# The tail of a graph and memory network: roots on GpSimd, Silu on ScalarE, chains in phase, the last steps in halves

### What does this kernel compute?

```python
def step(h, _):
    h = h + 0.01 * jnp.tanh(h)
    h = h * jax.nn.sigmoid(h)
    h = _layernorm(h, ln_w, ln_b)          # (h - mu) * rsqrt(var + EPS) * w + bias
    h = jnp.einsum('bsc,dc->bsd', h, W) + b
    return (h, None)
x, _ = jax.lax.scan(step, x, None, length=30)
```

### Which lines change?

The nine root instructions of the tail's chains become two on GpSimd: add EPS, then raise to the power -0.5. The gate is one ScalarE activation, Silu, in place of a tanh and a VectorE multiply, in the part behind the attention pieces; in the 12 steps beside the pieces the gate stays as it was. The engines' programs take both chains through the same phase, one after the other. Chain 1's last 12 steps are done as chains 2 and 3, each with two of the four tiles, with PSUM banks of their own. The values' types and the steps' mathematics stay the same.

```diff
+        power = sb("power", [P, TILES])
+        BASE = (ITERS * LASTF, 0, -SPLIT, -SPLIT)
+        INPUT = ((ITERS + 1) * LASTF + 1, 1, -SPLIT, -SPLIT)
...
+        HH, H1, SG = ([w, *(v[:, t, :] for t in TS[1:])] for w, v in ((hh[:], h2h), (h1[:], h21), (sg[:], h2s)))
+        HT = (hT[:], h2T, h2T[:, 0:HALF * P], h2T[:, HALF * P:S])
+        PSF = (psH, psH2, psH2[:, 0:HALF * P], bank[3][:, 0:HALF * P])
+        WIDTH, LO = (TILES, TILES, HALF, HALF), (0, 2 * TILES, 2 * TILES, 2 * TILES + HALF)
...
@@ gpsimd, behind the gathers
+            linked(gp.memset(power[:], -0.5))
+
+            def root(c, i, eps=EPS):
+                lo, w = LO[c], WIDTH[c]
+                gp.wait_ge(var_ready[c], rooted(c, i))
+                linked(gp.tensor_scalar(va[:, lo:lo + w], mv[:, lo:lo + w, 1], eps, None, ALU.add))
+                gp.tensor_tensor(ya[:, lo:lo + w], va[:, lo:lo + w], power[:, 0:w], ALU.pow).then_inc(root_ready[c], 1)
+
+            for i in range(OVERLAP):
+                root(0, i, 4 * EPS)
+            for i in range(SPLIT):
+                root(0, OVERLAP + i)
+                root(1, i)
+            for i in range(SPLIT, ITERS):
+                root(2, i)
+                root(3, i)
...
@@ tensor (the steps beside the attention pieces are as before)
-            for i in range(ITERS):
-                if OVERLAP + i < ITERS:
-                    step_T(0, OVERLAP + i)
-                    step_y(0, OVERLAP + i)
+            for i in range(SPLIT):
+                step_T(0, OVERLAP + i)
                 step_T(1, i)
+                step_y(0, OVERLAP + i)
                 step_y(1, i)
+            for i in range(SPLIT, ITERS):
+                step_T(2, i)
+                step_T(3, i)
+                step_y(2, i)
+                step_y(3, i)
...
@@ scalar
+            def step_silu(c, i):
+                act.wait_ge(CHAINS[c][1], BASE[c] + i + 1)
+                act.activation(H1[c], H1[c], ACT.Silu).then_inc(CHAINS[c][3], 1)
...
-            step_tanh(0, OVERLAP)
-            for i in range(ITERS):
+            for i in range(SPLIT):
                 k = OVERLAP + i
-                if k < ITERS:
-                    step_gate(0, k)
+                step_tanh(0, k)
                 step_tanh(1, i)
-                if k < ITERS:
-                    step_copy(0, k)
-                step_gate(1, i)
-                if k + 1 < ITERS:
-                    step_tanh(0, k + 1)
+                step_silu(0, k)
+                step_silu(1, i)
+                step_copy(0, k)
                 step_copy(1, i)
+            for i in range(SPLIT, ITERS):
+                for phase in (step_tanh, step_silu, step_copy):
+                    phase(2, i)
+                    phase(3, i)
...
@@ vector, step_norm
-                for one in rsqrt_steps(mv[:, lo:lo + TILES, 1], 4 * EPS, lo, TILES):
-                    done[c] = put(one())
-                    need(done[c])
...
@@ vector, step_out
+                dve.wait_ge(root_ready[c], rooted(c, i))
...
+            for i in range(SPLIT):
                 k = OVERLAP + i
                 restart()
-                if k < ITERS:
-                    step_add(0, k)
-                if i:
-                    step_out(1, i - 1)
-                if k < ITERS:
-                    step_norm(0, k)
+                step_add(0, k)
                 step_add(1, i)
-                if k < ITERS:
-                    step_out(0, k)
...
+                step_norm(0, k)
                 step_norm(1, i)
-            step_out(1, ITERS - 1)
...
+                step_out(0, k)
+                step_out(1, i)
...
+            for i in range(SPLIT, ITERS):
+                restart()
+                for phase in (step_add, step_norm, step_out):
+                    phase(2, i)
+                    phase(3, i)
```

More of the change, by code:

```diff
@@ L41 @@
 LASTB, LASTF = NB - 1, NB - 2
+PIECES = SLOTS + 4
+OVERLAP = PIECES // 3
+SPLIT = ITERS - OVERLAP
 FIRST, LAST = 3, NB - 1
@@ L251, in build @@
         CHAINS = ((th_ready, h1_ready, sg_ready, h2_ready, h2t_ready, h2tsb_ready, y_ready, f_ready),
[L252 to L255, removed]
+                  *(tuple(sem(n + c) for n in ("tanh_ready", "h1_ready", "tanh_half_ready", "h2_ready", "h2T_ready",
+                                               "h2Tcopy_ready", "y_ready", "h_ready")) for c in "234"))
+        BASE = (ITERS * LASTF, 0, -SPLIT, -SPLIT)
+        INPUT = ((ITERS + 1) * LASTF + 1, 1, -SPLIT, -SPLIT)
+        var_ready = [sem(f"variances{c}_ready") for c in range(4)]
+        root_ready = [sem(f"norm_factors{c}_ready") for c in range(4)]
+        root_chain = sem("gpsimd_chain")
         block = ctx.enter_context(nc.Block())
@@ L317, in build, with rooted, given @@
         PREP = (bank[3], bank[4], bank[5], bank[7])
-        HH, H1, SG = (hh[:], h2h), (h1[:], h21), (sg[:], h2s)
-        HT, PSF = (hT[:], h2T), (psH, psH2)
+        WIDE, HALF = slice(0, TILES), TILES // 2
+        TS = (WIDE, WIDE, slice(0, HALF), slice(HALF, TILES))
+        HH, H1, SG = ([w, *(v[:, t, :] for t in TS[1:])] for w, v in ((hh[:], h2h), (h1[:], h21), (sg[:], h2s)))
+        HT = (hT[:], h2T, h2T[:, 0:HALF * P], h2T[:, HALF * P:S])
+        PSF = (psH, psH2, psH2[:, 0:HALF * P], bank[3][:, 0:HALF * P])
+        WIDTH, LO = (TILES, TILES, HALF, HALF), (0, 2 * TILES, 2 * TILES, 2 * TILES + HALF)
         RDONE = [H * t + AHEAD for t in range(TILES)]
-        PIECES = SLOTS + 4
-        OVERLAP = PIECES // 3
+        def rooted(c, i):
+            return i + 1 - (SPLIT if c >= 2 else 0)
+        def given(c, i):
+            return (CHAINS[1][7], INPUT[1] + i) if c >= 2 and i == SPLIT else (CHAINS[c][7], INPUT[c] + i)
         def rows(t):
@@ L440, in _, with linked @@
                                               ).then_inc(gathered[i], 16)
+            links = [0]
+            def linked(ins):
+                links[0] += 1
+                ins.then_inc(root_chain, 1)
+                gp.wait_ge(root_chain, links[0])
+            linked(gp.memset(power[:], -0.5))
[12 more added lines that the diff above has]
+                root(3, i)
         @block.tensor
@@ L685, in step_T @@
                 pe.wait_ge(CHAINS[c][3], BASE[c] + i + 1)
-                transposes(PSF[c], rows(H1[c]), CHAINS[c][4])
+                transposes(PSF[c], rows(H1[c]), CHAINS[c][4], WIDTH[c])
             def step_y(c, i):
                 pe.wait_ge(CHAINS[c][5], BASE[c] + i + 1)
-                for t in range(TILES):
+                for t in range(WIDTH[c]):
                     last = pe.matmul(PSF[c][:, part(t)], HT[c][:, part(t)], wf[:], start=True, stop=True)
@@ L876, in step_tanh @@
             def step_tanh(c, i):
-                act.wait_ge(CHAINS[c][7], INPUT[c] + i)
+                act.wait_ge(*given(c, i))
                 act.activation(SG[c], HH[c] if i else hn[:], ACT.Tanh).then_inc(CHAINS[c][0], 1)
+            def step_silu(c, i):
+                act.wait_ge(CHAINS[c][1], BASE[c] + i + 1)
+                act.activation(H1[c], H1[c], ACT.Silu).then_inc(CHAINS[c][3], 1)
             def step_gate(c, i):
@@ L1240, in _ @@
             periods(dve, slot)
-            done = [0, 0]
             def step_add(c, i):
@@ L1247, in step_add, with step_gate @@
                                          op1=ALU.add).then_inc(CHAINS[c][1], 1)
-            def step_norm(c, i):
-                lo = 2 * TILES * c
+            def step_gate(c, i):
                 dve.wait_ge(CHAINS[c][2], BASE[c] + i + 1)
@@ L1254, in step_norm @@
                                          op1=ALU.mult).then_inc(CHAINS[c][3], 1)
+            def step_norm(c, i):
+                lo, w = LO[c], WIDTH[c]
                 dve.wait_ge(CHAINS[c][3], BASE[c] + i + 1)
-                for t in range(TILES):
+                for t in range(w):
                     a = put(dve.bn_stats(stats[:, lo + t, :], H1[c][:, t, :]))
                 need(a)
-                for t in range(TILES):
-                    a = put(dve.bn_aggr(mv[:, lo + t, :], stats[:, lo + t, :]))
-                need(a)
-                for one in rsqrt_steps(mv[:, lo:lo + TILES, 1], 4 * EPS, lo, TILES):
-                    done[c] = put(one())
-                    need(done[c])
+                for t in range(w):
+                    a = dve.bn_aggr(mv[:, lo + t, :], stats[:, lo + t, :])
+                a.then_inc(var_ready[c], 1)
             def step_out(c, i):
-                lo = 2 * TILES * c
+                lo = LO[c]
                 dve.wait_ge(CHAINS[c][6], BASE[c] + i + 1)
-                for t in range(TILES):
+                dve.wait_ge(root_ready[c], rooted(c, i))
+                for t in range(WIDTH[c]):
                     last = dve.scalar_tensor_tensor(out=HH[c][:, t, :], in0=PSF[c][:, part(t)], scalar=ya[:, lo + t:lo + t + 1],
@@ L1295, in _ @@
                 burst(1, 1, i)
-                (step_add, step_norm, step_out)[i % 3](0, i // 3)
+                if i % 3 == 0:
+                    step_add(0, i // 3)
```

(35 more changed lines are left out.)

### Where does the old version spend its time?

One profiled execution on the slowest core, in us unless ns is written; L12 is line 12 of the kernel. 1 busy time (PEld: TensorE's weight loads), 2 busy tenths in 40 slices (PEclk: granted clock), 3 DMA queues, 4 the chain that ended last, 5 costly groups with the idle time before them and its releaser, 6 DMA issues.

```text
span 10950.8 us, 208267 instructions
## 1 busy us (share of the span) xinstructions
PE 9230.5 (84%) x63844; PEld 7946.2 (73%) x63844; DVE 8428.9 (77%) x40726; ACT 6101.6 (56%) x19220; POOL 7860.7 (72%) x8259
## 2 busy tenths in 40 slices
PE   7778888888888888888888888888888888888774
PEld 5667777777777777777777777777777777777653
DVE  5556678788787878878787887878888787887778
ACT  3445555555555555655555565555556555555542
POOL 5777777777777777777777777777777777777700
PEclk8888899999999999999999999999999999999975
DMA  3333333333333333333333333333333333333300
GB/s 95 110 109 108 112 109 108 110 109 111 107 111 110 107 111 109 109 109 111 109 108 111 109 109 109 110 108 110 111 107 111 109 109 110 109 109 106 106 12 2
DMA packets 441874, 1136.60 MB, mean 104 GB/s; under 512 B 134864, under 2 KB 162000, under 8 KB 440656
## 3 DMA queue, kind: packets, MB, share of 16 engines
q0 software_dynamic: 393216, 1074.27, 34.4%
q1 hardware_dynamic: 47568, 49.04, 1.5%
HBM read 1118.57 MB, written 4.19 MB: 103 GB/s over the span
## 4 chain that ended last, share of the span: by engine, by line
POOL 70%; issue 24%; PE 3%; DVE 2%; ACT 1%; POOLq 0%; DVEq 0%; ACTq 0%; DMA 0%
POOL G L438 70%; PE bank L691 1%; PE bank L446 1%; PE bank L485 0%; DVE G L1270 0%; PE bank L490 0%; DVE hh L1270 0%; DVE G L1253 0%; DVE h L1253 0%; DVE stats L1257 0%; POOLq L436 0%; DVE pr L1015 0%; DVE nm L1017 0%; DVE h L1246 0%; PE bank L571 0%
## 5 line engine op out<-in xcount | busy, mean ns | idle before, releaser
L438 POOL DMA_INDIRECT G<-in_table,row x8192 | 7852.8, 959 | 2555.4 <-issue 2494.8
L571 PE MATMUL bank<-dg,G 128*128 128x128 f32 x16384 | 3484.4, 297 | 541.6 <-issue 435.4
L573 PE MATMUL bank<-G,dg 128*128 128x128 f32 x16384 | 3425.0, 294 | 0.0
L571 PEld LDWEIGHTS bank<-dg,G 128*128 128x128 f32 x16384 | 2763.7, 212 | 684.1 <-issue 553.0
L573 PEld LDWEIGHTS bank<-G,dg 128*128 128x128 f32 x16384 | 2751.5, 211 | 0.0
L799 ACT ACTIVATE dg<-ident,wt 128x128 f32<-128x128 f32 x8192 | 2497.1, 399 | 0.0
L794 ACT ACTIVATE prT<-bank 128x512 f32<-128x512 f32 x1494 | 754.9, 538 | 1509.6 <-PE bank L446 1509.4
L485 PE MATMUL bank<-kT,qz 128*128 128x512 f32 x2048 | 1072.1, 606 | 58.2 <-ACT qz L785 38.8
L490 PE MATMUL bank<-vv,prT 128*128 128x16 f32 x8192 | 1004.7, 263 | 44.3 <-ACT prT L794 44.3
L490 PEld LDWEIGHTS bank<-vv,prT 128*128 128x128 f32 x8192 | 968.4, 193 | 90.9 <-ACT prT L794 69.2
L653 PE MATMUL bank<-VV,prT 128*128 128x128 f32 x2560 | 472.4, 321 | 519.1 <-ACT prT L794 519.1
(11 more groups left out here) (216 smaller groups left out, 15368.8 us busy)
## 6 DMA issues: line engine op xcount, KB each, us to landing
G<-in_table,row POOLq DMA_INDIRECT x8192
adjA<-in_adj SPq DMA_DIRECT2D x64, 256.0 KB, 3.0
adjB<-in_adj SPq DMA_DIRECT2D x64, 256.0 KB, 2.8
xin<-in_x SPq DMA_DIRECT2D x16, 256.0 KB, 4.0
x<-in_x SPq DMA_DIRECT2D x16, 256.0 KB
out_y<-xo SPq DMA_DIRECT2D x15, 256.0 KB, 2.6
G<-in_pkq SPq DMA_DIRECT2D x1, 512.0 KB, 7.1
G<-in_pkk SPq DMA_DIRECT2D x1, 512.0 KB, 8.3
```

The lines of the kernel that those rows point to most:

```text
L438: gp.indirect_dma_start(out=G[i][:, j, :], out_offset=None, in_=a["table"][:, :], in_offset=bass.IndirectOffsetOnAxis(ap=row[i][:, j:j + 1 ...
L571: pe.matmul(psK, G[i][:, j, 0:D], dg[:, j, :], start=j == 0, stop=j == TOPK - 1, skip_group_check=True)
L573: last = pe.matmul(psV, dg[:, j, :], G[i][:, j, D:2 * D], start=False, stop=j == TOPK - 1, skip_group_check=True)
```

### What were the times without the change?

| | |
|---|---|
| time, median of 3 | 10942.81 us (10942.49 to 10943.92) |
| the profiled execution | 10952.5 us, span 10950.8 us |
| last gather by GpSimd | before 10450 us |
| two chains in turn | 18 steps, about 10651 to 10856 us |
| one chain alone | 12 steps, to the end |

### What was predicted before the run?

The prediction took the last batch's final steps, a serial chain from tanh to output, to bound the kernel. Its terms, 65 + 42 + 14 - 1 = 120 us, gave 10,822 us, between 10,785 and 10,862.

### Did it help?

The kernel now needs 0.97% less time.

The changed kernel takes 10835.79 us, median of 4 runs (10832.39 to 10852.64), beside 10942.65 us (10937.89 to 10943.92) for the kernel before: a ratio of 0.9903, 95% interval 0.9891 to 0.9915, 107 us less.

The account below looks back on a forecast made before the run.

Parts of the forecast that it names:

- The 18 steps of two chains: Two chains after the attention heads: relieving VectorE takes a step from 11.38 us to 7.8 us, saving about 65 us.
- The clock: Two-chain steps: TensorE's work in one block gives a mixture of the clock levels, 7.8 us a step.
- The 8.8 us laid out for the low clock: Two-chain step in phase, if TensorE stays at its low clock: 8.8 us, against 6.4 us at the high clock.
- The last 12 steps: One chain alone at the end: half-width chains hide each other, step from 7.87 us to 4.4 us, saving about 42 us.
- Beside attention: Overlapped part: VectorE's root delays the next head's maximum; 12 steps save about 1.2 us each, 14 us.
- The price left out: Way to end slower: GpSimd's power takes some 6 us, steps at least 12 us, kernel about 11,000 us; slower 0.03.
- The table load: One load of another function table costs about 1 us, taken off the savings.

### Why was the prediction right, and where its steps were not?

The forecast was 10,822 us, 120 us less, within 10,785 to 10,862; measured were 10835.79 us, 107 us less. Inside the profiles the tail lost 109.9 us.

That the sum came this near is in part luck: the stage of two chains gave 7 us more than forecast, the steps beside attention 10 us less, the last steps 3 us less, and 5 us were lost at the end of the kernel, which the sum did not hold.

The main cause of the gain is that the change took apart a loop through both chains. While two chains ran, a step took 11.38 us, twice 5.69 us: the output of one chain on VectorE, behind it in its program the other chain's gate multiply, that chain's transposes, copy and products at the low clock, its output, and so on. The changed kernel's step takes 7.34 us, and the stage 72 us less. Moving the roots to GpSimd does not touch this loop: with that alone the step stayed at 11.39 us and the kernel's ratio was 0.9997 (0.9987 to 1.0006), although VectorE's share fell from 90% to 63%. With the roots on GpSimd, two parts each open it. Silu, which takes the gate off VectorE, in the old order brought the step from 11.39 to 8.68 us; the phase order, with the gate still on VectorE, brought it to 8.31 us; both together bring it to 7.34 us. Once the loop is open the roots count: with Silu and the phase order, but the roots on VectorE, the step took 9.67 us and VectorE worked through it without a wait, so the roots are worth 2.3 us a step there and 69 us of the tail (ratio 0.9960). The granted clock rose with the shorter steps, and not all of the gain is its own: with Silu in the old order two steps in a row at 0.50 and 0.51 took 8.88 us each, 2.5 us less than the 11.39 us at the same clock with the roots moved alone. How much of the 4.0 us the clock gave in the whole change is not shown, as none of its steps in this stage ran at the low level throughout. Neither Silu alone nor the phase order alone in the old kernel was tried.

- **The 18 steps of two chains, forecast 65 us, measured 72.** The size was near, its reason was not. The forecast took VectorE's 90% as the limit and counted 4.9 us of its work as relief; 3.5 us of that were roots, which VectorE did while it had to wait for TensorE anyway. It also took the phase order for a cost, since starts and ends hide less; with the old order put back into the changed kernel the step was longer, 8.68 us, because there an output stands close behind its own variances and waits 1.31 us for GpSimd, and in phase that is covered by the other chain's statistics.
- **The clock, forecast as a mixture of the two levels because TensorE's work lies in one block.** The mixture came, 0.71 in the stage; the reason given for it is not shown, as with the old order put back, two blocks a step, the clock was 0.66. With extra products in TensorE's gaps, a step at a granted clock of 1.00 took 6.30 us where 6.4 had been laid out, and a mean of 0.87 gave 6.87 us. The 8.8 us laid out for the low clock were not tested. The Trainium skill (TensorE: Matmul & The Clock Gate, section Part 1: The HAM clock gate) says that the chip halves TensorE's clock when it has been idle and gives it back when it is busy; the trace agrees on the two levels, eight products taking 2.07 us at the low one and 1.14 to 1.16 us at the high one.
- **The last 12 steps, forecast 42 us, measured 39 up to the start of the last store** (95.2 to 56.3 us). The full-width chain was read well, root hidden and multiply on the path: done wide, the changed kernel's step took 7.14 us in place of 7.87. Halves hide each other as expected, 4.55 us for 4.4, but only because the roots are on GpSimd: with the roots back on VectorE the halves took 7.18 us, no better than one wide chain. A half's root takes as many instructions as a whole one's, eighteen of about 0.2 us a step, and VectorE has 40.05 / 12 = 3.3 us of other work in it.
- **The end of the kernel, at nothing in the forecast, 5 us lost.** The last store landed 2.31 us after its start in both kernels; the span ended 2.71 us after that start before, and 7.76 us after it now. GpSimd's program now ends with the last root, and its closing record, a DRAIN, took 10.0 us from 10840.5 us on, to 10850.5 us, as the last of the five engines (two rows of the timeline, and the closing records of GpSimd and SyncE, each as duration in ns and start in us):

```profile
10840.58 0.72 POOL L475 TENSOR_TENSOR ya<-va,power 128x2 f32<-128x2 f32 x1
L108 POOLq DRAIN  x1: 10003/10003/10003, 10840.5 to 10840.5; - x1
...
10843.01 0.40 SPq L361 DMA_DIRECT2D out_y<-G  x1
L108 SPq DRAIN  x1: 13/13/13, 10845.5 to 10845.5; - x1
```

In the kernel before this record lies behind the gathers (24.1 us from 10405.8 us on), beside other work. In all six kernels with roots on GpSimd the span ended 9.47 us after its last power, whenever the store began.
- **Beside attention, forecast 14 us, measured 3.6.** This term was mis-sized. Eight profiles show it: 163.1 and 161.8 us with the roots on VectorE, 155.1 to 159.5 us (mean 157.1) with them on GpSimd, about 5 us. The forecast counted 1.2 us a step of the root's 1.8 us as delay of the next head's maximum. In one step after the change VectorE is free for that head 1.8 us sooner, but is then idle for 1.16 us until the scores are there, so that it starts 0.65 us sooner (3.16 us behind the start of the gate multiply, before 3.81 us).
- **The price left out.** No row priced the power on GpSimd; the forecast left it out and named 6 us as the way to lose. It takes 1.04 us for 128x4 values, 0.72 us for 128x2, with 0.23 us for the add ahead of it. In the wide pair it hides except at the high clock; in the halves it ends VectorE's wait in the steps at the high clock.
- **The table load, forecast about 1 us.** One in the tail, as assumed, 1.28 us, though tanh, Silu and copy then alternate for 30 steps. ScalarE's timeline at the change of function:

```profile
10652.05 0.63 ACT L926 ACTIVATE G<-hn 128x512 f32<-128x512 f32 x1 [2.35 <-DVE hn L1023]
10652.70 1.28 ACT L930 ACT_TABLE_LOAD   x1
10653.99 0.63 ACT L930 ACTIVATE h<-h 128x512 f32<-128x512 f32 x1
```

The Trainium skill (ScalarE: Activation LUTs, section What ACT_TABLE_LOAD costs) gives 1283 ns for the load, which agrees, and about 2.66 us for a switch with its drain; here the next activation starts 10653.99 - 10652.68 = 1.31 us after the tanh ahead of the load ended, so the measured 1.31 us stands for the switch.

### What carries over to other kernels?

An engine that is 90% busy need not be the limit: before moving its work, follow the path from one output to the next, through the program order of the shared engine, and see whether the work lies on it or inside another engine's time. When two chains share engines, work with a long latency on a helper engine pays most if the order puts the other chain's work between its start and its use. Splitting a lone serial chain in halves brings much only if no per-chain fixed cost, here nine small instructions, doubles with it. Work given to a helper engine at the very end of a kernel also moves the end of that engine's program; look for what comes last behind the last store.

### What did the runs show of the hardware?

- GpSimd's add of 128x4 values took 0.23 us in the whole change, 0.31 us at most. In both kernels with the old order it took 0.57 us in 35 cases each, in all of which it ran beside VectorE's 0.66 us add of two SBUF operands and ended just behind it (10702.82 + 0.57 beside 10702.65 + 0.66 us), and about 0.23 us in nearly all others. The Trainium skill (GPSIMD Engine Reference, section Specifications) says that the two engines share their SBUF interfaces, with contention when a VectorE instruction has two SBUF inputs; the trace agrees. In the whole change, 18 of these adds ran beside VectorE's statistics, which read one SBUF operand, and took 0.23 us. The cause is read from these overlaps and was not tested by itself.
- The granted clock while two chains ran, with the same transposes and products in each step: 0.50 at a step of 11.38 us (two blocks of TensorE's work a step), 0.67 at 9.67 us (one block), 0.66 at 8.68 us (two blocks), 0.70 at 8.31 us and 0.71 at 7.34 us (one block). It rose with the shorter steps in either order; whether the grouping adds to it is not shown.
- A power of two small operands takes GpSimd 1.04 us for four values a partition and 0.72 us for two: an estimate from these two sizes is 0.4 us fixed and 0.16 us a value.
- The kernel's end came 9.47 us after GpSimd's last power in all six kernels that have one in the tail, with a closing record of 10.0 to 10.3 us on that engine; on SyncE that record took 0.01 us. What GpSimd does in this time is not shown.
